# Expert tiles transposed and fused with the closing sums, W1 fetched for each tile, last batch's scores in fours

## What was changed

The expert loop and the closing part become one loop. For each tile: W1's 128x512 slice is fetched from memory by a DMA into a ring of four, W1's product is made transposed (four 128x128 products, the weights stationary), VectorE takes the maximum with -b1 into hT, and W2's product is read straight from the table, with one more matmul that adds a row b2p. That row, b2 + b1 x W2 for each expert, is made once, at step 19 of the second attention. Groups of four tiles (the last of 3, 2 and 2) then pass the closing norms in sorted order, 2 to 14 steps behind the tile, and GpSimd adds each tile's rows into the output by an indirect DMA with addition. For this the first layer also stores x1 into the output, each row of y is sent with its token's number (144 numbers in place of 128), and the padding rows get numbers of their own behind the output. In the first layer the last batch's scores are issued four heads at a time and use two of the banks of the maxima beside the three of their own. The index lists lose the ones for the way back.

```diff
+        def bank_of(b, h):
+
+            if b < LAST:
+                return psB[:, (16 * b + h) % 3, :]
+            return psB[:, h % 5, :] if h % 5 < 3 else psA[:, h % 5 - 3, :]
+
...
-                pe.wait_ge(S["b_free"], count(16 * b + h - 2))
+                if b < LAST or h < 3:
+                    pe.wait_ge(S["b_free"], count(16 * b + h - 2))
+                elif h < 5:
+                    pe.wait_ge(S["a_free"], 16 * B1)
+                else:
+                    pe.wait_ge(S["b_free"], 16 * b + h - 4)
                 depth = 26 if h < HALF else 27
                 for c in range(2):
-                    last = T.matmul(psB[:, (16 * b + h) % 3, c * L1:(c + 1) * L1],
+                    last = T.matmul(bank_of(b, h)[:, c * L1:(c + 1) * L1],
...
-                    if here:
+                    if here and next_:
                         scores(i, 2 * g)
                         scores(i, 2 * g + 1)
+                    if here and not next_ and g % 2 == 0:
+                        for h in range(2 * g, 2 * g + 4):
+                            scores(i, h)
                     if here and g in (3, 5, 7):
...
+            def x1_out(b):
+
+                sp.dma_start(out[b * L1:(b + 1) * L1, :].rearrange("(p c) d -> p c d", p=P),
+                             x_all[:, 2 * b:2 * b + 2, :]).then_inc(kept, 16)
+
...
+YROW = P + 16
+NPAD = NE + NS - NT
 CHUNK = 8
 SORT_AT = {16: 0, 17: 1, 20: 2}
+BIAS_AT = 19
 SEND_AT = {17: (0, 0), 18: (0, 4), 19: (1, 0), 20: (1, 4), 21: (2, 0), 22: (2, 4)}
...
+                if isinstance(t, int) and t == BIAS_AT:
+                    pe.wait_ge(loaded, 16 * len(loads))
+                    pe.wait_ge(S["p_ok"], 8 * NSTEP)
+                    T.transpose(psS[0][:, 0:NE * DF // P], w["b1n"][:, :], ident[0:NE * DF // P, 0:NE * DF // P]
+                                ).then_inc(S["b1_full"], 1)
+                    pe.wait_ge(S["biases"], 2)
+                    for e in range(NE):
+                        to = psS[e // 4][0:1, (e % 4) * P:(e % 4 + 1) * P]
+                        for f in range(DF // P):
+                            last = T.matmul(to, w["b1T"][:, e * 4 + f:e * 4 + f + 1], w["w2"][:, f, e * P:(e + 1) * P],
+                                            start=(f == 0), stop=(f == DF // P - 1))
+                    last.then_inc(S["b2_full"], 1)
...
+                if isinstance(t, int) and t == BIAS_AT + 1:
+                    dve.wait_ge(S["b2_full"], 1)
+                    dve.wait_ge(S["ids_ok"], 3)
+                    for k in range(2):
+                        V.tensor_tensor(w["b2p"][0:1, k * 512:(k + 1) * 512], psS[k][0:1, :],
+                                        w["b2r"][0:1, k * 512:(k + 1) * 512], ALU.add).then_inc(S["biases"], 1)
...
+            G.memset(zeros[:, :, :], 0.0).then_inc(S["ids_ok"], 1)
+            pool.wait_ge(S["ids_ok"], 1)
+            G.iota(zeros[:, :, P:P + 1].bitcast(I32), [[1, NPAD]], base=B1 * L1, channel_multiplier=NPAD
+                   ).then_inc(S["zeros_ok"], 1)
+            G.memset(y_all[:, :, P:], 0.0)
+            G.memset(w["b2p"][:, :], 0.0)
+            G.memset(w["top"][:, :], 0.0).then_inc(S["ids_ok"], 1)
+            pool.wait_ge(S["ids_ok"], 2)
+            G.memset(w["top"][0:1, :], 1.0).then_inc(S["ids_ok"], 1)
+            G.iota(y_all[:, :, P:P + 1].bitcast(I32), [[1, NT]], base=0, channel_multiplier=NT
+                   ).then_inc(S["ids_ok"], 1)
+            pool.wait_ge(S["ids_ok"], 4)
             for e in range(NE):
...
+RING = 24
+WRING = 8
+SIZES = [4] * 8 + [3, 2, 2]
+FIRST = [sum(SIZES[:g]) for g in range(len(SIZES))]
+GROUPS = len(SIZES)
...
+            def turn(t):
+                pe.wait_ge(S[f"ys{t % RING}"], 16 * (t // RING + 1))
+                if t >= 2:
+                    pe.wait_ge(S["yT_ok"], t - 1)
+                T.transpose(psT[t % 2][:, 0:P], ys[:, t % RING, 0:P], ident[:, :]).then_inc(S["t_full"], 1)
+
+            def hidden(t):
+                pe.wait_ge(S["yT_ok"], t + 1)
+                pe.wait_ge(S[f"own{t % 4}"], 16 * (t // 4 + 1))
+                if t >= 2:
+                    pe.wait_ge(S["h_ok"], t - 1)
+                for f in range(NF):
+                    last = T.matmul(psH[t % 2][:, f * P:(f + 1) * P], own[:, t % 4, f * P:(f + 1) * P],
+                                    yT[:, t % 3, :], start=True, stop=True)
+                last.then_inc(S["h_full"], 1)
+
+            def output(t):
+                g = group(t)
+                k = t - FIRST[g]
+                e = pe.value_load(w2_i[0:1, t:t + 1], min_val=0, max_val=(NE - 1) * P)
+                pe.wait_ge(S["h_ok"], t + 1)
+                if k == 0 and g >= 2:
+                    pe.wait_ge(S["z0_ok"], g - 1)
+                to = psO[g % 2][:, k * P:(k + 1) * P]
+                T.matmul(to, w["top"][:, :], w["b2p"][:, bass.ds(e, P)], start=True, stop=False)
+                for f in range(NF):
+                    last = T.matmul(to, hT[:, t % 2, f, :], w["w2"][:, f, bass.ds(e, P)], start=False,
+                                    stop=(f == NF - 1))
+                last.then_inc(S["o_full"], 1)
+
+            turn(0)
+            turn(1)
+            for t in range(NS + 1):
+                if t < NS:
+                    hidden(t)
+                if t + 2 < NS:
+                    turn(t + 2)
+                if t >= 1:
+                    output(t - 1)
...
+            def relu(t):
+
+                e = dve.value_load(b1_i[0:1, t:t + 1], min_val=0, max_val=(NE - 1) * NF)
+                dve.wait_ge(S["h_full"], t + 1)
+                if t >= 2:
                     dve.wait_ge(S["o_full"], t - 1)
...
+                V.tensor_tensor(hT[:, t % 2, :, :], psH[t % 2][:, :].rearrange("p (f n) -> p f n", f=NF),
+                                w["nb1T"][:, bass.ds(e, NF)].unsqueeze(2).broadcast_to([P, NF, P]),
+                                ALU.max).then_inc(S["h_ok"], 1)
+
+            def summed(g):
+                n = SIZES[g]
+                dve.wait_ge(S["o_full"], ends(g))
+                if g >= 2:
+                    dve.wait_ge(S["z1_ok"], ends(g - 2))
+                V.tensor_tensor(z0[:, g % 2, 0:n, :], psO[g % 2][:, 0:n * P].rearrange("p (k d) -> p k d", d=P),
+                                ys[:, FIRST[g] % RING:FIRST[g] % RING + n, 0:P], ALU.add).then_inc(S["z0_ok"], 1)
+
+            def statistics(kind, g, ks, src):
+                if ks[0] == 0:
+                    dve.wait_ge(S["z0_ok" if kind == 0 else "z2_ok"], g + 1)
+                    dve.wait_ge(S[f"mv{kind}"], g)
+                for k in ks:
+                    V.bn_stats(st[kind][:, k, :], src[:, k, :]).then_inc(S[f"st{kind}"], 1)
+
+            def moments(kind, g):
+                dve.wait_ge(S[f"st{kind}"], ends(g))
+                dve.wait_ge(S[f"agg{kind}"], g)
+                for k in range(SIZES[g]):
+                    last = V.bn_aggr(mv[kind][:, k, :], st[kind][:, k, :])
+                last.then_inc(S[f"mv{kind}"], 1)
+                dve.wait_ge(S[f"mv{kind}"], g + 1)
+                if g >= 2:
+                    dve.wait_ge(S[f"rs{kind}"], g - 1)
+                n = SIZES[g]
+                V.tensor_scalar(nm[kind][:, g % 2, 0:n], mv[kind][:, 0:n, 0], -1.0, None, ALU.mult)
+                V.tensor_scalar(ve[kind][:, g % 2, 0:n], mv[kind][:, 0:n, 1], EPS, None, ALU.add
+                                ).then_inc(S[f"agg{kind}"], 1)
+
+            def affine(g):
+                n = SIZES[g]
+                dve.wait_ge(S["z1_ok"], ends(g))
+                if g >= 2:
+                    dve.wait_ge(S["w_ok"], ends(g - 2))
+                V.tensor_tensor(z2[:, g % 2, 0:n, :], z1[:, g % 2, 0:n, :],
+                                w["g2r"][:, :].unsqueeze(1).broadcast_to([P, n, P]), ALU.mult
+                                ).then_inc(S["z2_step"], 1)
+                dve.wait_ge(S["z2_step"], g + 1)
+                V.tensor_tensor(z2[:, g % 2, 0:n, :], z2[:, g % 2, 0:n, :],
+                                w["be2r"][:, :].unsqueeze(1).broadcast_to([P, n, P]), ALU.add
+                                ).then_inc(S["z2_ok"], 1)
+
+            for t in range(STEPS):
+                if t < NS:
+                    relu(t)
+                if (g := at(t, 2)) is not None:
+                    summed(g)
+                    statistics(0, g, range(0, min(2, SIZES[g])), z0[:, g % 2, :, :])
+                if (g := at(t, 3)) is not None:
+                    if SIZES[g] > 2:
+                        statistics(0, g, range(2, SIZES[g]), z0[:, g % 2, :, :])
+                    moments(0, g)
+                if (g := at(t, 8)) is not None:
+                    affine(g)
+                if (g := at(t, 9)) is not None:
+                    statistics(1, g, range(SIZES[g]), z2[:, g % 2, :, :])
+                    moments(1, g)
...
+            def turned(t):
                 act.wait_ge(S["t_full"], t + 1)
...
+                if t >= 3:
```

(169 more changed lines are left out.)

203 lines of the change are left out of this document (32 added, 171 removed).

## The program it belongs to

```python
def _moe(x, Wg, W1, b1, W2, b2):
    xf = x.reshape(S * B, D)                      # 4096 tokens, D = 128
    idx = jnp.argmax(xf @ Wg.T, axis=-1)          # E = 8 experts, DF = 512
    for e in range(E):
        m = (idx == e)[:, None].astype(xf.dtype)
        h = jax.nn.relu(xf @ W1[e] + b1[e])
        out = out + m * (h @ W2[e] + b2[e])
    return out.reshape(S, B, D)
y = _layer_norm(x + _mha(x, Wqkv, bqkv, Wo, bo), g1, be1)
z = _layer_norm(y + _moe(y, Wg, W1, b1, W2, b2), g2, be2)
# and around both layers
x = x + _layernorm(_L0_attn_ref(_layernorm(x), ...))
x = x + _layernorm(_L0_ffn_ref(_layernorm(x), ...))
```

## Baseline

| what | measured |
|---|---|
| runs | 764.3 us median (750.58 to 766.88) |
| busy over the span | PE 583.6 us, DVE 461.2, ACT 391.6, POOL 294.6 |
| 620 to 640 us, experts | PE busy 20.00 us, DVE 13.30, ACT 12.41, POOL 0.00; clock 1.00 |
| 640 to 660 us, experts | PE busy 20.00 us, DVE 13.93, ACT 12.88, POOL 0.00; clock 1.00 |
| 704 to 720 us, closing | PE busy 0.00 us, DVE 11.05, ACT 6.26, POOL 13.50; clock 0.50 |
| 530 to 540 us, end of second attention | PE busy 5.71 us, DVE 3.56, ACT 1.24, POOL 7.93; clock 0.50 |
| first W1 product of the experts in the chain | 581.29 us |
| W1 product, 128x512, PSUM add of b1 (DVE) | 684 ns in 620 to 660 us |
| DVE in 660 to 754 us | aggregates 6.2 us (64), z sum 5.5 (8), g2 5.5 (8), be2 5.7 (8), two small forms 2.7 and 2.6 (16 each) |
| GpSimd in 553 to 569 us | one indirect send each 1.26 us, busy 0.96 |

### Profiler output for the unedited kernel

The page is one execution under the profiler, slowest core; times in us unless marked ns, Lnnn a source line. Parts: engine busy times, 40 slices in busy tenths (PEclk is TensorE's granted clock), DMA queues, the critical chain, the costliest instruction groups (busy, mean ns, idle before and its releaser), DMA issues. The chain is left out here.

```text
span 753.8 us, 16521 instructions
## 1 busy us (share of the span) xinstructions
PE 583.6 (77%) x5290; PEld 415.8 (55%) x5290; DVE 461.2 (61%) x1252; ACT 391.6 (52%) x990; POOL 294.6 (39%) x554
## 2 busy tenths in 40 slices
PE   4999999999999999999548888887411999980000
PEld 3665666666666666666337777776410777760000
DVE  2555666667666666664137888789551666653676
ACT  1025665656565656566228978786100566650435
POOL 5402233333333333112242577676871000007884
PEclk9559999999999999999759999997555999995555
DMA  5000000000000000000084000000111111111121
GB/s 148 6 1 3 2 3 10 10 9 10 10 9 10 10 10 10 10 10 9 19 257 141 1 3 2 0 0 15 40 49 52 54 56 56 56 38 42 59 65 57
DMA packets 27361, 25.43 MB, mean 34 GB/s; under 512 B 3864, under 2 KB 22048, under 8 KB 27296
## 3 DMA queue, kind: packets, MB, share of 16 engines
q1 hardware_dynamic: 19088, 17.58, 7.8%
q0 software_dynamic: 2048, 4.20, 1.8%
q10 hardware_dynamic: 6160, 2.82, 1.3%
HBM read 14.49 MB, written 7.73 MB: 29 GB/s over the span
## 5 line engine op out<-in xcount | busy, mean ns | idle before, releaser
L369 DVE TENSOR_REDUCE nmax<-psA 128x2 f32<-128x512 f32 x256 | 165.3, 688 | 120.7 <-PE psA L200 120.4
L497 ACT ACTIVATE pr<-psB 128x512 f32<-128x512 f32 x256 | 138.9, 595 | 127.9 <-PE psB L212 127.8
L200 PE MATMUL psA<-km,q 24*128 24x256 f32 x768 | 138.9, 425 | 3.8 <-POOL km L589 2.1
L212 PE MATMUL psB<-q,km 26*128 26x256 f32 (+1 forms) x768 | 113.7, 411 | 0.0
L200 PEld LDWEIGHTS psA<-km,q 24*128 24x128 f32 x768 | 91.3, 196 | 29.5 <-issue 17.6
L1559 POOL DMA_INDIRECT moe<-moe_sorted,back_i x32 | 32.8, 1024 | 110.5 <-DMA moe_sorted<-os 102.0
L212 PEld LDWEIGHTS psB<-q,km 26*128 26x128 f32 (+1 forms) x768 | 71.5, 189 | 1.4 <-issue 0.9
L589 POOL TENSOR_TENSOR km<-kraw,rows_of 128x768 f32<-128x768 f32 x16 | 23.5, 1466 | 118.6 <-DVEq L348 114.0
L226 PE MATMUL psO<-pr,v 128*32 128x256 f32 x1024 | 69.4, 389 | 0.0
L1432 DVE COPY own<-e_first 128x1152 f32 x39 | 29.6, 760 | 39.4 <-PE psH L1397 24.8
L563 POOL TENSOR_SCALAR ve<-mv_r 128x2 f32<-128x2 f32 x16 | 3.7, 231 | 127.4 <-DVE mv_r L330 127.4
(11 more groups left out here) (194 smaller groups left out, 1272.2 us busy)
## 6 DMA issues: line engine op xcount, KB each, us to landing
ys<-y_sorted SPq DMA_DIRECT2D x39, 64.0 KB, 1.7
moe_sorted<-os ACTq DMA_DIRECT2D x39, 64.0 KB, 1.6
xs<-x_all SPq DMA_DIRECT2D x16, 128.0 KB
e_first<-W SPq DMA_DIRECT2D x1, 2048.0 KB, 8.4
e_first<-b SPq DMA_DIRECT2D x1, 2048.0 KB, 19.5
out<-xs SPq DMA_DIRECT2D x8, 256.0 KB
x_all<-x SPq DMA_DIRECT2D x1, 1536.0 KB, 10.7
q<-mT SPq DMA_DIRECT2D x64, 4.0 KB
```

Of the source, the lines that this page charges most:

```text
L200: last = T.matmul(psA[:, n % 2, c * L1:(c + 1) * L1], queries(b, h, depth, slice(c * P, (c + 1) * P)), keys(b, h, depth, slice(0, L1)), st ...
L212: last = T.matmul(psB[:, (16 * b + h) % 3, c * L1:(c + 1) * L1], keys(b, h, depth, slice(c * P, (c + 1) * P)), queries(b, h, depth, slice( ...
L369: V.tensor_reduce(nmax[:, b % 2, :, h], psA[:, n % 2, :].rearrange("p (c m) -> p c m", c=2), AX.X, ALU.max, negate=True).then_inc(S["a_fre ...
L497: A.activation(pr[:, h % PRING, :, :].rearrange("p c l -> p (c l)"), psB[:, (16 * b + h) % 3, :], ACT.Exp, scale=SCALE1).then_inc(S["b_fre ...
```

## Timing with the edit

Faster: a run takes 4.1% less time than it did.

The changed kernel took 719.8 us (median of 4 runs, 718.0 to 725.9) against 757.9 us for the kernel before (4 runs, 750.6 to 766.9, run beside it). The ratio is 0.9593, with a 95% interval of 0.9520 to 0.9666. It is a ratio of undisturbed runs, and for the kernel before those lie near 751 us (medians of 750.6 and 751.2 us beside the experiments): the gain is about 31 us, less than the two medians suggest. The profiled execution after took 718.0 us, its span is 715.9 us.

The account below looks back on a forecast made before the run. TensorE bounds the expert stage before; fused, three engines run near 2.1 us a tile. Stage and tail make 136 us in place of 173: 764 - 37 + 4, about 731, likeliest 724 us with better tail overlap; range 702 to 748.

Parts of the forecast that it names:

- an overlap of the tail: End of the kernel: part of the tail should overlap better than counted, moving the sum of about 731 to 724 us.
- TensorE's time for a tile: Expert stage: four transposes (0.44 us) go, one bias product comes; about 2.11 us a tile in place of 2.30.
- The pace in the fused loop: Fused expert loop: three engines near 2.1 us with waits between them, 2.45 us a step, 96 us plus 5 for slow clock.
- GpSimd's part: Fused loop: an indirect send of 1.26 us, two powers a group of 1.13 us each, with products about 2.0 us.
- The backlog: GpSimd at TensorE's end: behind by up to 14 tiles, 14 sends and six powers, about 27 us.
- The tail: Behind TensorE's end: about 27 us of GpSimd sends and powers, then the last landing of 7.8 us.
- The landing: End of the tail: the last addition lands 7.8 us after its issue at the least.
- Ahead of the stage: Before the expert stage: bias products, new constants and stores cost, scores in fours give back; net plus 4 us.
- The 32 bias products: Second attention, step 19: run at the low clock and stall that step; part of the net plus 4 us.
- The scores in fours: First layer, last batch: scores issued four heads at a time give back one or two us.
- GpSimd's new constants: Ahead of the expert stage: the new constants and stores together cost some us, within the net plus 4 us.
- The way in which it could have been slower: Output additions land one after another at 7.8 us, 39 take 304 us, time about 925 us; chance of slower 0.05.

Follow-up runs that it names:

- The tile loop alone: The changed kernel without its closing part (norms, g2 and be2, outer norm and additions into the output left out): 673.9 us, ratio 0.8963.

## Looking back

### Why the forecast was right, and where it was off

**The main cause.** The closing part now runs beside the tile loop and no longer behind it. The tile loop alone takes 98.1 us and the old closing part 76.8 us, 174.9 us one after the other; fused they take 143.8 us. These 31 us are the whole gain of the runs (0.9593 of 751 us). The faster tile is nearly nothing of it. The closing part was also rebuilt, with additions in place of the gathers and the last sum. It was not run by itself behind the loop, but GpSimd's share of it alone is 63.1 us of additions and 31.6 us of powers (which overlap in part), no less than the old part's 76.8 us, so by this estimate the rebuilding does not explain the gain.

**How much of the hit was luck.** The forecast gave 724 us, with a range of 702 to 748, and the measured 719.8 us lies in it, by this mechanism. From the first W1 product to the end it put 136 us, and measured are 715.9 - 580.9 = 135.0 us, but that is 9 us too much in the loop and 8 us too little in the tail. The sum also started from 764 us, 13 us above the 751 us to which the ratio refers, and took off 7 us for an overlap of the tail that did not come. Counted from 751 us its terms give 718 us, and 711 us with that overlap. It forecast a gain of 40 us and 31 were measured.

**TensorE's time for a tile.** It was put at 2.11 us, four transposes fewer and one bias product more. The chain shows 2.12 us, against 2.30 us before. But that was not the pace that counted, and the gain of 0.18 us on 39 tiles, 7 us, was mostly spent at the stage's start, at a term that the forecast did not have: SyncE issues four fetches of W1, 4.9 us, ahead of the first tile's load. From the stage's start to the first W1 product it is 8.8 us in the kernel after and 3.5 us before. Putting the loads first made that product 2.9 us earlier and gave no time that shows (718.6 us): the first tiles then ran longer at the low clock, and the third tile's product came no earlier (585.61 against 585.41 us).

**The pace in the fused loop.** It was put at 2.45 us a tile, with 5 us for the slow clock: 101 us. From the first W1 product (580.9 us) to the start of the last W2 product (672.9 us) it was 92 us, so this term was 9 us too long. TensorE is held up little by the work laid beside it: busy 19.2 and 18.8 us of 20 in the middle stretches, against 20.0 before. The loop alone needed 88 us for the same.

**GpSimd's part.** The forecast named the right engine for the tail and sized it too low: 1.26 us for an indirect addition, read from a send that only writes, and 2.0 us a tile in all. Measured were 1.6 us of issue and 0.3 us to the next, and with two powers a group 2.6 us a tile (four additions and two powers in 10.2 us, from the power at 639.98 to the one at 650.18 us). TensorE needed 2.36 us a tile (92 us for 39), so GpSimd was the slower one from its first addition on. The backlog itself is for the most part the stagger of the steps: 15 tiles had passed TensorE at the first addition (616.3 us), and 17 additions were left at TensorE's last product; the forecast had 14. The price of one addition on GpSimd's queue, 1.9 us with the gap and not 1.26, is the term that missed. That the addition makes the difference was shown by leaving it out: with indirect stores that overwrite, the issue took 1.05 us, each made 32 packets in place of 144, and the kernel took 711.3 us.

**The tail.** It was put at 35 us behind TensorE, 27 of issue (14 sends of 1.26 us and six powers, which by themselves add up to 24) and 7.8 of landing. Measured are 715.9 - 672.9 = 43 us, with 17 additions and 7 powers still to be issued. The landing was read from the wrong place: the 7.8 us of idle time before the stage were long because of the padding stores. The last addition landed 3.3 us after its start, and the span ended 715.9 - 712.3 = 3.6 us after its issue was over. That GpSimd's queue is the tail was shown twice. With the additions replaced by plain stores from ScalarE's queue the kernel took 691.9 us and only 15.7 us were left behind the last W2 product. With the scales moved to VectorE (its power left out) it took 712.0 us and 28.7 us were left, though the tiles themselves ended 7 us later. The traces speak against two rivals. The DMA engines were busy for only 0.27 to 0.31 of the time from 680 us to the end, so the moving of the data does not set the pace there. And from 700 us on VectorE did nothing, and an addition still held GpSimd for 1.53 to 1.60 us, so it is not VectorE's work beside it that makes it long.

**Ahead of the stage.** A loss of 4 us was forecast for the work ahead of the stage, and there was none: the last send was issued 0.8 us earlier than before. The 32 bias products took 7.15 us at full clock, not at the low one. They did hold TensorE, as forecast: the product behind them followed without a pause at 538.32 us, where it started at 535.13 us before. This cost nothing, because GpSimd's sends, with 0.30 us between them, set the time there. The scores in fours were worth more than the one or two us expected: TensorE began its last product of the first layer 3.9 us earlier. GpSimd's new constants, 4.1 us of fills ahead of the first norm of the second attention in place of 0.84, ate nearly all of it: the first token product came at 385.32 us against 385.65 before, and with the scores in fours alone at 381.53 us. The times of that run (ratio 0.9982, interval 0.9947 to 1.0017) are too coarse to show it, so this rests on the trace.

**The way in which it could have been slower.** Additions that land one after another, 7.8 us each, would have cost 304 us. They land 3.4 us (median) after the start of their issue and overlap with the next; no engine waited for one until SyncE's wait at the very end. The ring of eight output tiles never ran out: ScalarE's waits at the last step are all for GpSimd's scales.

**What stays open.** Why the padding stores took twice as long in one profiled execution of the kernel before was not tried. Nor was the rebuilt closing part run behind the loop, without the overlap.

### What to carry to other kernels

A part that leaves the bound engine idle is worth laying over the loop that fills it, and the gain is to be counted as the sum of the two alone less the fused time; a faster loop beside it may give nothing. Then the queue that serves both parts sets the end: count its instructions for a tile, gaps included. This price times the tiles by which the closing steps stay behind (here 15, and two more from its slower pace) is the tail behind the last tile. An indirect DMA that adds is not priced by one that writes.

### What the runs showed of the hardware

- An indirect addition of 64 KB (128 rows of 512 bytes) held GpSimd's queue for 1.60 us and made 144 packets; the same indirect store without addition 1.03 us and 32 packets (medians; packets over 39 tiles, from queue totals).
- The first tiles of the expert stage, behind 24 us in which TensorE was idle, ran at the lower of its two levels, 0.50 of full speed or 1.2 GHz (granted clock 0.50 until 583 us, 1.00 from 584 us): 8 records took 1.91 us in place of 1.06 us. Starting TensorE 2.9 us earlier, with gaps between the tiles, left the third tile where it was. The Trainium skill, in "TensorE: Matmul & The Clock Gate", section "What's actually happening", names the same two levels, 1.2 and 2.4 GHz.
- The same powers on GpSimd, 128x4, took 1.01 to 1.04 us where nothing else was in flight there and are mostly shown with 1.62 us where they directly follow an addition, overlapping it in the timeline. The chain counts 1.08 to 1.09 us for most of them, so the longer figure is not all cost.
